# A product in three parts instead of one in plain fp32: the input times Ws in a recurrent kernel

## The chip, the cores and the metric

One NeuronCore of a Trainium2 chip runs the whole program. The metric is the device time of one execution in microseconds; the median of three runs is given. TensorE (PE) does the matrix products, VectorE (DVE), ScalarE (ACT) and GpSimd (POOL) the rest, SyncE (SP) issues most transfers.

## The reference, cut to what matters

Four layers are added to x (16 sequences, 512 steps, 512 features) one after another. The change touches the first; the second sets the pace.

```
# layer 0: conv, two projections, a scan over time
conv = conv_b + sum(x_pad[:, k:k + L] * conv_w[k] for k in range(16))
proj = conv @ Wp + bp                     # 512 x 128
B_t, C_t = softplus(proj[..., :64]), tanh(proj[..., 64:])
u = x @ Ws + bs                           # 512 x 64
state = decay * state + dt * B_t * u      # each step
x = x + (C_t * state) @ Wo + bo
# layer 1: an LSTM of 512 steps, hidden size 512
a = x_t @ Wx + b + h @ Wh                 # 512 x 2048 each
c = f * c + i * g;  h = o * tanh(c)
x = x + h
# layers 2 and 3: 16 experts with a gate, then a mask from a cumulated softmax
```

## The kernel before, in words

The kernel has three phases. The first, recur_phase, runs layers 0 and 1 together and scatters the mixed rows for layer 2; expert_phase and finish_phase do the rest and are not touched.

The first phase works on tiles of 16 time steps for all 16 sequences (LTILE = 256 columns); there are NLT = 32 tiles, and 512 steps in all. The function tiles (L185) writes the first four and last four tiles out and puts those between into a hardware loop of eight tiles a turn. Each engine has its own function tile(n, pair, four, ahead), which goes through the 16 steps st and does, in each, its part of the LSTM step and then one or more pieces of work for another tile. Which piece stands in which step is written by hand in constants (L179 to L183). There is no planner.

In a step TensorE first finishes the recurrent product with the second half of h (recur, L431: 16 columns of h for each 32-column part of the array, plain fp32, recorded at L436 as 64 matmuls in all with the half that stands before the next step). Then comes input_products (L420), the product of the next tile's input with Wx, in three single-pass products for each of four k (split_products, L919 to L921: high with high, high with low, low with high). In certain steps there follows more: project (L363, the projection with Wp, recorded at L372) in steps 1 and 9, turn_rows (L410, recorded at L417) in steps 6 and 13, inputs (L375, the product with Ws, recorded at L384, in two halves) in steps 7 and 14, outputs (L397, recorded at L406 and L407) in steps 10 and 11. Last, TensorE waits for the first half of the new h and issues recur for it. A plain fp32 product stands as two matmuls in the records, one in fp32r as one.

VectorE in a step: turn (L760, recorded at L762) transposes the gates of each half, add_inputs (L765, L767) adds the input product, new_cell (L771) and new_hidden (L782, L784) make cell and h, with ScalarE's tanh (L633, L634, L636) between. Pieces of the convolution of tile n + 3 (L678) are strewn between. After them stand, in this order, state_part (the scan of tile n + 2 in steps 4 to 8: add_soft L682, drive_of L686, scan L694, gate_state L704, split_state L713), add_block (L722), split_low (L743), mix_in (L750, recorded at L756, in steps 5 and 10) and keep_x2 (L736, L740, in steps 7 and 15).

ScalarE, after the tanh of a step: keep_inputs (L546, L548), the softplus of tile n + 2 (L516, L527) in steps 2 and 3, state_high (L531: L535, L536) in step 8, split_high (L538, L542) in steps 12 and 13, weigh_last (L551, L560) in steps 4 and 9, keep_rows (L564, L572) in steps 7 and 14. GpSimd scatters the kept rows (L322). SP loads a window half for tile n + 4 once the convolution of tile n + 3 has read it and once the product with Ws has (L218 to L224).

The product with Ws for tile m = n + 3 is read by drive_of (L689) in step 5 of the next tile, which adds bs, multiplies by B_t and turns the order of the axes. Its result sits in PSUM bank 5, partitions 0 to 63.

Of the kernel before, what the change touches and what calls it, by code (L numbers as in the profile page):

```python
# [20 lines left out]
F32 = mybir.dt.float32  # L21
# [6 lines left out]
P = 128  # L28
# [13 lines left out]
E = 16  # L42
# [60 lines left out]
def recur_phase(nc, ctx, ins, carve, banks, keep, first, x2_d, slot_d, rows_d, y_d):  # L103
# [16 lines left out]
    x1_hi, x1_lo = ([carve(KD, LTILE, dt=F32R) for _ in range(2)] for _ in range(2))  # L120
    stream = [carve(KD, B, 1 + LSTEPS) for _ in range(4)]
    zeros = carve(ZROWS * D, at=carve.last - 4 * KD * (B + LTILE))
    hist = carve(KD, LSTEPS * B)
    mix, rows = carve(KD, P), carve(D)
    wp, ws = carve(KD, 2 * N_STATE), carve(KD, N_STATE)
    wo_pair, wo_rest = carve(D, dt=F32R), carve(D, dt=F32R)
# [6 lines left out]
    c_gate, z_relu, z_abs = [carve(LTILE)[0:N_STATE] for _ in range(3)]  # L133
    drive, state = carve(B, LSTEPS)[0:N_STATE], carve(B, LSTEPS)[0:N_STATE]
    y = carve(LTILE)[0:N_STATE]
# [14 lines left out]
    expert_no, slot_base, onehot, segment, count = (carve(E, SEG, at=at + 2048 + 4096 * i) for i in range(5))  # L150
    window1 = carve(KD, WIN, at=at + 2048 + 4096 * 5)

    gate_ps, xw_ps = banks[0:2], banks[2:4]
    conv_ps = [banks[2 + k // 2][:, k % 2 * LTILE:(k % 2 + 1) * LTILE] for k in range(KD)]
    proj_ps, u_ps = banks[4][:, 0:LTILE], banks[5][0:N_STATE, 0:LTILE]
    out_ps, rows_ps, psum_off = banks[6:8], banks[7], banks[7]

# [11 lines left out]
             "xw_summed", "xw_ready", "x2_done", "halo_ready", "share_ready", "weighed", "mixed",  # L169
             "rows_turned", "rows_ready", "index_ready", "diag_ready", "conv1_summed", "conv1_ready", "scattered", "pool_passed", "sp_passed", "center_landed"]  # L170
    s = {n: ctx.enter_context(nc.semaphore("rc_" + n)) for n in names}
# [7 lines left out]
    CONV_AT = [[0, 5, 10, 15, 18, 21, 24, 28, 32], [0, 5, 10, 13, 17, 20, 23, 27, 32]]  # L179
    PROJECT_AT, INPUTS_AT, PROJECT_NEXT_AT, OUTPUTS_AT = 1, (7, 14), 9, (10, 11)  # L180
    SOFT_AT, SCAN_AT, BLOCK_AT, SPLIT_AT, KEEP_X2_AT = 2, 4, (11, 12), (12, 13), (7, 15)
# [13 lines left out]
    def later(n, first):  # L195

        return not (isinstance(n, int) and n < first)

    def by_vector(m):
# [9 lines left out]
    with nc.Block() as block:  # L209
# [150 lines left out]
        def _(pe):  # L360
# [14 lines left out]
            def inputs(m, q):  # L375
# [10 lines left out]
                last.then_inc(s["u_part"], 1)  # L386

            def convolve1(k):

                pe.wait_ge(s["window1_landed"][k // 2], 16)  # L390
                for i in range(TAPS):
                    pe.wait_ge(s["diag_ready"], TAPS * k + i + 1)
                    last = mm(conv_ps[k], diag[:, TAPS * k + i, :], window1[:, k, i * B:i * B + LTILE],
                              start=i == 0, stop=i == TAPS - 1)
                last.then_inc(s["conv1_summed"], 1)
# [84 lines left out]
            def tile(n, pair, four, ahead):  # L480
                for st in range(LSTEPS):
# [14 lines left out]
                    if ahead >= 3 and st in INPUTS_AT:  # L496
                        inputs(n + 3, INPUTS_AT.index(st))
                    if ahead >= 2 and st in OUTPUTS_AT:
# [14 lines left out]
        def _(act):  # L513
# [17 lines left out]
            def state_high(m):  # L531
                act.wait_ge(s["y_made"], m + 1)
                if later(m, 1):
                    act.wait_ge(s["out_done"], 2 * m)
                a(y_pair[0:N_STATE], y, ACT.Copy).then_inc(s["y_high_ready"], 1)  # L535
                a(y_high[0:N_STATE], y, ACT.Copy).then_inc(s["y_high_ready"], 1)  # L536

            def split_high(m, four, q):  # L538
# [7 lines left out]
            def keep_inputs(m, par, q):  # L546
                act.wait_ge(s["xw_summed"], NBLK * m + q + 1)
                a(xw[par][:, :, q, :], xw_ps[q % 2][:, 0:LTILE].rearrange("p (b t) -> p t b", b=B), ACT.Identity,  # L548
                  bias=bias[:, q:q + 1], scale=0.5).then_inc(s["xw_ready"], 1)
# [31 lines left out]
            act.wait_ge(s["rest_zeroed"], 2)  # L581
            a(y_high[N_STATE:], ones[N_STATE:], ACT.Copy).then_inc(s["y_ones"], 1)
            a(wo_pair, wo, ACT.Copy, scale=2.0).then_inc(s["wo_high"], 1)
            a(wo_rest[N_STATE:], bo_rows[N_STATE:], ACT.Copy, scale=2.0).then_inc(s["wo_high"], 1)
# [43 lines left out]
            def tile(n, pair, four, ahead):  # L628
                for st in range(LSTEPS):
# [7 lines left out]
                    if ahead >= 1:  # L637
                        keep_inputs(n + 1, (four + 1) % 2, st)
                    if ahead >= 2 and st == SOFT_AT:
                        soft_first(n + 2)  # L640
# [18 lines left out]
        def _(dve):  # L659
# [26 lines left out]
            def drive_of(m):  # L686
                dve.wait_ge(s["bt_ready"], m + 1)
                dve.wait_ge(s["u_part"], 2 * m + 2)
                v.scalar_tensor_tensor(out=drive.rearrange("p b t -> p t b"),  # L689
                                       in0=u_ps.rearrange("p (t b) -> p t b", b=B),  # L690
                                       scalar=bs, in1=z_relu.rearrange("p (t b) -> p t b", b=B), op0=ALU.add,
                                       op1=ALU.mult).then_inc(s["drive_ready"], 1)
# [11 lines left out]
            def gate_state(m):  # L704
                dve.wait_ge(s["state_ready"], m + 1)
                dve.wait_ge(s["gate_c_ready"], m + 1)
                if later(m, 1):
                    dve.wait_ge(s["y_high_ready"], 2 * m)
                v.scalar_tensor_tensor(out=y.rearrange("p (b t) -> p b t", b=B), in0=state, scalar=delta,
                                       in1=c_gate.rearrange("p (t b) -> p b t", b=B), op0=ALU.mult,  # L710
                                       op1=ALU.mult).then_inc(s["y_made"], 1)
# [6 lines left out]
            def state_part(m, i):  # L718

                (add_soft, drive_of, scan, gate_state, split_state)[i](m)  # L720

            def add_block(m, pair, four, q):  # L722
                dve.wait_ge(s["center_landed"], 16 * (m + 1))
                dve.wait_ge(s["out_done"], 2 * m + q + 1)
                if q == 0 and isinstance(m, int) and m == 2:
                    dve.wait_ge(s["zero_stored"], 16 * (E * CAP // (ZROWS * P) + 1))
                if q == 0 and later(m, 4):
                    dve.wait_ge(s["x2_stored"][four % 2], 16 * (pair - 1))
                    dve.wait_ge(s["mixed"], 2 * KD * (m - 3))
                    dve.wait_ge(s["halo_ready"], m - 2)  # L730
# [92 lines left out]

            dve.wait_ge(s["small_landed"], small_loads)
            dve.wait_ge(s["wo_high"], 2)
            v.scalar_tensor_tensor(out=wo_rest[0:N_STATE], in0=wo[0:N_STATE], scalar=2.0,
# [50 lines left out]
            def tile(n, pair, four, ahead):  # L877
                for st in range(LSTEPS):
# [18 lines left out]
                    if last > first:  # L897
                        convolve(n + 3, q, first + 2, last)
                    if ahead >= 2 and SCAN_AT <= st < SCAN_AT + 5:
                        state_part(n + 2, st - SCAN_AT)  # L900
# [631 lines left out]
```

## Time and profile before

| what | value |
|---|---|
| median of 3 runs | 4065.67 us (4064.42 to 4066.13) |
| the profiled execution, its own time | 4065.98 us |
| its span, first to last instruction | 4064.0 us |
| mean granted TensorE clock | 0.989 |
| TensorE matmul busy | 3882.5 us, 96% of the span |
| TensorE weight loads busy | 2553.4 us, 63% |
| VectorE busy | 3026.2 us, 74% |
| ScalarE busy | 1700.8 us, 42% |
| GpSimd busy | 302.9 us, 7% |
| matmuls at L436 (recurrent product) | 32768, 1870.8 us busy |
| matmuls at L384 (input with Ws) | 256, 69.4 us busy |

A busy share is an average over the whole span. Matmuls overlap in the records, so the distance from the start of one to the start of the next says more than the duration of one. For work that repeats in steps, the timeline of one step is the view to read: what starts when, and behind whose idle time.

### The profile page before, as it was taken

How to read it: one execution, taken by the hardware profiler on the slowest of the kernel's cores; microseconds unless marked ns; L12 is line 12 of the kernel's file. 1: busy time of each engine (PE TensorE's matmuls, PEld its weight loads, DVE VectorE, ACT ScalarE, POOL GpSimd, SP SyncE).
4: the chain of work that ended last, by engine and by line, in shares of the span. 5: the costliest groups of instructions: out<-in, count | busy, mean ns of one | idle time of the engine just before them, and what ended most of it. 6: DMA issues, size and time to landing. Idle time of an engine off the chain costs nothing. (4 is left out here: it accounts for less than half of the span.)

```text
span 4064.0 us, 112079 instructions
## 1 busy us (share of the span) xinstructions
PE 3882.5 (96%) x44162; PEld 2553.4 (63%) x44162; DVE 3026.2 (74%) x9889; ACT 1700.8 (42%) x5364; POOL 302.9 (7%) x346
## 2 busy tenths in 40 slices
PE   7999999999999999999999999999879999999896
PEld 6566666666656666665666666666457777778453
DVE  8788888888878888887888888876555555554598
ACT  5344333333433333333433333333334444444475
POOL 2000000000000000000000000000000000000354
PEclk9999999999999999999999999999989999999998
DMA  5411111112111111121111111210134554454573
GB/s 214 116 28 28 28 35 28 33 30 38 28 28 27 35 28 33 30 38 28 27 28 35 28 28 33 38 20 12 56 103 170 186 191 170 165 187 173 210 276 138
DMA packets 421658, 317.35 MB, mean 78 GB/s; under 512 B 298169, under 2 KB 331449, under 8 KB 418084
## 3 DMA queue, kind: packets, MB, share of 16 engines
q1 hardware_dynamic: 399440, 234.57, 21.8%
q0 software_dynamic: 17696, 66.79, 4.2%
q10 hardware_dynamic: 4020, 9.10, 0.6%
q8 instruction: 339, 5.55, 0.6%
q14 instruction: 163, 1.34, 0.1%
HBM read 210.03 MB, written 100.70 MB: 76 GB/s over the span
## 5 line engine op out<-in xcount | busy, mean ns | idle before, releaser
L436 PE MATMUL bank<-buf,buf 128*16 128x256 f32 x32768 | 1870.8, 380 | 61.6 <-DVE buf L784 50.4
L436 PEld LDWEIGHTS bank<-buf,buf 128*16 128x16 f32 x32768 | 905.2, 97 | 882.1 <-DVE buf L784 77.3
L919 PE MATMUL bank<-buf,buf 128*128 128x256 f32 (+1 forms) x3072 | 1039.5, 338 | 2.7 <-DVE buf L1218 1.5
L920 PE MATMUL bank<-buf,buf 128*128 128x256 f32 (+1 forms) x3072 | 980.9, 319 | 0.0
L921 PE MATMUL bank<-buf,buf 128*128 128x256 f32 (+1 forms) x3072 | 980.3, 319 | 0.0
L678 DVE SCALAR_TENSOR_TENSOR buf<-buf,buf,buf 128x256 f32<-128x256 f32 x1860 | 845.7, 480 | 0.8 <-issue 0.8
L762 DVE STREAM_TRANSPOSE buf<-bank 128x256 f32<-128x256 f32 x1024 | 459.3, 449 | 452.5 <-PE bank L436 412.5
L633 ACT ACTIVATE buf<-buf 128x96 f32<-128x96 f32 x1024 | 290.5, 284 | 1128.2 <-DVE buf L767 1127.9
L919 PEld LDWEIGHTS bank<-buf,buf 128*128 128x128 f32 x3072 | 581.1, 189 | 254.8 <-issue 210.9
L921 PEld LDWEIGHTS bank<-buf,buf 128*128 128x128 f32 x3072 | 583.4, 190 | 44.1
L920 PEld LDWEIGHTS bank<-buf,buf 128*128 128x128 f32 x3072 | 584.2, 190 | 41.2
L636 ACT ACTIVATE buf<-buf 128x32 f32<-128x32 f32 x1024 | 235.2, 230 | 637.3 <-DVE buf L779 637.3
L767 DVE SCALAR_TENSOR_TENSOR buf<-buf,buf 128x128 f32<-128x128 f32 x1024 | 294.7, 288 | 21.1 <-DVE buf L762 1.4
L322 POOL DMA_INDIRECT expert_in_scratch<-buf,buf x63 | 80.0, 1270 | 2413.9 <-ACT buf L572 2371.0
L548 ACT ACTIVATE buf<-bank,buf 128x256 f32<-128x256 f32 x512 | 234.3, 458 | 14.0 <-PE bank L921 14.0
L784 DVE SCALAR_TENSOR_TENSOR buf<-buf,buf 128x32 f32<-128x32 f32 x1024 | 193.4, 189 | 62.6 <-ACT buf L636 14.2
L779 DVE SCALAR_TENSOR_TENSOR buf<-buf,buf 128x32 f32<-128x32 f32 x1024 | 196.3, 192 | 35.9 <-DVE buf L776 0.6
L1006 PE MATMUL bank<-buf,buf 128*128 128x512 f32 x512 | 222.2, 592 | 0.0
L634 ACT ACTIVATE buf<-buf 128x32 f32<-128x32 f32 x1024 | 218.4, 213 | 0.0
L1223 DVE SCALAR_TENSOR_TENSOR buf<-buf,buf,buf 128x512 f32<-128x512 f32 x64 | 48.0, 750 | 205.4 <-ACT buf L1178 205.4
L773 DVE SCALAR_TENSOR_TENSOR buf<-buf,buf 128x32 f32<-128x32 f32 x1024 | 175.7, 172 | 17.8 <-ACT buf L633 14.7
L776 DVE SCALAR_TENSOR_TENSOR buf<-buf,buf 128x32 f32<-128x32 f32 x1024 | 188.3, 184 | 0.0
(145 smaller groups left out, 2909.4 us busy)
## 6 DMA issues: line engine op xcount, KB each, us to landing
buf<-in_wk SPq DMA_DIRECT2D x16, 2048.0 KB, 10.7
buf<-in_wv SPq DMA_DIRECT2D x16, 2048.0 KB, 9.4
buf<-x_scratch SPq DMA_DIRECT2D x32, 1024.0 KB, 7.7
buf<-in_xT SPq DMA_DIRECT2D x62, 496.0 KB, 3.8
buf<-in_xB SPq DMA_DIRECT2D x32, 512.0 KB, 3.7
expert_in_scratch<-buf POOLq DMA_DIRECT2D x16, 1024.0 KB, 23.6
x_scratch<-buf SPq DMA_DIRECT2D x32, 512.0 KB, 9.4
buf<-expert_in_scratch SPq DMA_DIRECT2D x16, 1024.0 KB, 12.5
```

Of the source, the lines that this page charges most:

```text
L436: last = mm(gate_ps[hf][32 * j:32 * j + B, 0:HCOLS], hist[:, k, at_step(slot_at)], wh[:, k, j * GCOLS + hf * HCOLS:j * GCOLS + (hf + 1) * ...
L548: a(xw[par][:, :, q, :], xw_ps[q % 2][:, 0:LTILE].rearrange("p (b t) -> p t b", b=B), ACT.Identity, bias=bias[:, q:q + 1], scale=0.5).then ...
L633: a(gate[hf], pre[hf][:, 0:6, :], ACT.Tanh, scale=0.5).then_inc(s["ifo_ready"][hf], 1)
L634: a(gcand[hf], pre[hf][:, 6:8, :], ACT.Tanh).then_inc(s["g_ready"][hf], 1)
L636: a(tanh_c[hf], cell[hf], ACT.Tanh, scale=0.5).then_inc(s["tc_ready"][hf], 1)
L678: v.scalar_tensor_tensor(out=conv[:, k, :], in0=src, scalar=taps[:, k, i:i + 1], in1=conv[:, k, :], op0=ALU.mult, op1=ALU.add).then_inc(s[ ...
L762: v.transpose(turned_g[hf].rearrange("p g b -> p (g b)"), gate_ps[hf][:, 0:HCOLS])\
L767: v.scalar_tensor_tensor(out=pre[hf], in0=turned_g[hf][:, :, 0:B], scalar=0.5, in1=xw[par][:, st, 8 * hf:8 * hf + 8, :], op0=ALU.mult, op1 ...
L919: nc.tensor.matmul(out, left[0], right[0], start=first, stop=False)
L920: nc.tensor.matmul(out, left[0], right[1], start=False, stop=False)
L921: return nc.tensor.matmul(out, left[1], right[0], start=False, stop=last)
L1006: last = self.nc.tensor.matmul(self.r_ps[m % 2][:, 0:T], self.wr[:, k, m * P:(m + 1) * P], self.xr[i % self.XR_RING][:, k, :], start=k == ...
```

## The change

Ws is split once into a high part that fp32r holds and the rest, and both stand side by side in ws_pack (128 columns). For tiles 3 to 31 the input of a tile is split in the same way: ScalarE copies a half of it to fp32r (inputs_high, steps 4 and 8), and VectorE subtracts that from the input (inputs_low, steps 5 and 9). TensorE then runs, for each of the four k, one product of the pair with the high input (128 columns, into 128 partitions of bank 5) and one of the high part of Ws with the low input (64 columns, added to partitions 0 to 63). The first half stays in step 7, the second moves from step 14 to step 10, ahead of the output products. ScalarE adds bs to partitions 64 to 127 and leaves the sum in y (keep_u_low, step 11). drive_of adds PSUM's partitions 0 to 63 to it and then multiplies, two instructions where one stood. The split input takes no new memory: it lies in the stream buffer that add_block fills in step 11, which now waits for both halves of the product. For tile 3's input, made in tile 0, it lies in the buffer of mix and rows. Tiles 0 to 2 keep the old product.

```diff
+    xs_at = [carve.last - 4 * KD * B * (1 + LSTEPS) * (3 - i) for i in range(4)]
...
-    wp, ws = carve(KD, 2 * N_STATE), carve(KD, N_STATE)
+    xs_first = carve.last - 4 * KD * P
+    wp, ws_pack = carve(KD, 2 * N_STATE), carve(KD, 2 * N_STATE, dt=F32R)
...
+    ws = carve(KD, N_STATE, at=carve.last + 4 * KD * WIN)
+    xs = [(carve(2, LTILE, dt=F32R, at=i), carve(2, LTILE, dt=F32R, at=i + 8 * LTILE)) for i in xs_at + [xs_first]]
...
+    u_pair, u_low = banks[5][:, 0:LTILE], banks[5][N_STATE:2 * N_STATE, 0:LTILE]
...
-    PROJECT_AT, INPUTS_AT, PROJECT_NEXT_AT, OUTPUTS_AT = 1, (7, 14), 9, (10, 11)
+    PROJECT_AT, INPUTS_AT, PROJECT_NEXT_AT, OUTPUTS_AT = 1, (7, 10), 9, (10, 11)
+    XS_HIGH_AT, XS_LOW_AT, U_LOW_AT = (4, 8), (5, 9), 11
...
+    def xs_of(n, four):
+
+        return xs[4] if isinstance(n, int) and n == 0 else xs[(four + 2) % 4]
...
+            def packed_inputs(n, four, q):
+                m = n + 3
+                high, low = xs_of(n, four)
+                pe.wait_ge(s["xs_ready"], 2 * n + q + 1)
+                if q == 0:
+                    pe.wait_ge(s["ws_ready"], 1)
+                    pe.wait_ge(s["drive_ready"], m)
+                for k in (2 * q, 2 * q + 1):
+                    left = [(ws_pack[:, k, :], high[:, k - 2 * q, :], u_pair),
+                            (ws_pack[:, k, 0:N_STATE], low[:, k - 2 * q, :], u_ps)]
+                    for i in (0, 1) if k < KD - 1 else (1, 0):
+                        last = mm(left[i][2], left[i][0], left[i][1], start=k == 0 and i == 0,
+                                  stop=k == KD - 1 and i == 0, skip_group_check=True)
                 last.then_inc(s["u_part"], 1)
...
                     if ahead >= 3 and st in INPUTS_AT:
-                        inputs(n + 3, INPUTS_AT.index(st))
+                        packed_inputs(n, four, INPUTS_AT.index(st))
...
+            def inputs_high(n, pair, four, q):
+                if q == 1:
+                    act.wait_ge(s["u_part"], 2 * (n + 3) + 1)
+                elif later(n, 2):
+                    act.wait_ge(s["x2_stored"][four % 2], 16 * pair)
+                    act.wait_ge(s["mixed"], 2 * KD * (n - 1))
+                    act.wait_ge(s["halo_ready"], n)
+                elif isinstance(n, int) and n == 1:
+                    act.wait_ge(s["zero_stored"], 16 * (E * CAP // (ZROWS * P) + 1))
+                act.wait_ge(s["window_landed"][q], 16 * (n + 3))
+                a(xs_of(n, four)[0], window[:, two(q), HALO:], ACT.Copy).then_inc(s["xs_high"], 1)
+
+            def keep_u_low(n):
+                act.wait_ge(s["u_part"], 2 * (n + 3) + 2)
+                act.wait_ge(s["y_ready"], n + 3)
+                a(y, u_low, ACT.Identity, bias=bs).then_inc(s["u_low_ready"], 1)
...
+            a(ws_pack[:, :, 0:N_STATE], ws, ACT.Copy).then_inc(s["ws_high"], 1)
...
             def drive_of(m):
                 dve.wait_ge(s["bt_ready"], m + 1)
+                if later(m, 3):
+                    dve.wait_ge(s["u_low_ready"], m - 2)
+                    v.tensor_tensor(y, u_ps, y, ALU.add).then_inc(s["u_ready"], 1)
+                    dve.wait_ge(s["u_ready"], m - 2)
+                    v.tensor_tensor(drive.rearrange("p b t -> p t b"), y.rearrange("p (t b) -> p t b", b=B),
+                                    z_relu.rearrange("p (t b) -> p t b", b=B), ALU.mult).then_inc(s["drive_ready"], 1)
+                    return
...
+            def inputs_low(n, four, q):
+                high, low = xs_of(n, four)
+                dve.wait_ge(s["xs_high"], 2 * n + q + 1)
+                v.tensor_tensor(low, window[:, two(q), HALO:], high.bitcast(F32), ALU.subtract)\
+                    .then_inc(s["xs_ready"], 1)
...
+                if q == 0 and later(m, 2) and not (isinstance(m, int) and m == NLT - 1):
+                    dve.wait_ge(s["u_part"], 2 * m + 4)
...
+            dve.wait_ge(s["ws_high"], 1)
+            v.tensor_tensor(ws_pack[:, :, N_STATE:], ws, ws_pack[:, :, 0:N_STATE].bitcast(F32),
+                            ALU.subtract).then_inc(s["ws_ready"], 1)
...
+                    if ahead >= 3 and st in XS_LOW_AT:
+                        inputs_low(n, four, XS_LOW_AT.index(st))
```

inputs_low stands behind the step's pieces of the convolution and ahead of state_part; inputs_high and keep_u_low stand behind keep_inputs and ahead of the rest of ScalarE's step. add_block's new wait is the one on u_part.

## Rows read from the trace of the kernel before

**Rows 1.** Windows view: us, each engine's busy us (count), clock, DMA share, GB/s

```profile
95.00:2980.00 2885.00, 2818.70 (x39687) 1765.19 (x39684) 2283.81 (x8620) 1112.67 (x4214) 103.05 (x157) 1.00 0.17 34
```

**Rows 2.** Timeline, VectorE, tile 10, steps 5 to 10: start, us, operation [idle before <-releaser]

```profile
1031.05 0.45 DVE L762 STREAM_TRANSPOSE buf<-bank 128x256 f32<-128x256 f32 x1 [0.85 <-PE bank L436]
...
1033.06 0.19 DVE L784 SCALAR_TENSOR_TENSOR buf<-buf,buf 128x32 f32<-128x32 f32 x1
...
1035.39 1.11 DVE L756 SCALAR_TENSOR_TENSOR buf<-buf,buf,buf 128x128 f32<-128x128 f32 x4
1036.43 0.43 DVE L762 STREAM_TRANSPOSE buf<-bank 128x256 f32<-128x256 f32 x1
...
1038.38 0.19 DVE L784 SCALAR_TENSOR_TENSOR buf<-buf,buf 128x32 f32<-128x32 f32 x1
...
1040.62 0.23 DVE L697 SCALAR_TENSOR_TENSOR buf<-buf,buf,buf 64x16 f32<-64x16 f32 x1
1040.88 0.68 DVE L700 TENSOR_TENSOR_SCAN buf<-buf,buf 64x256 f32<-64x256 f32 x1
1041.89 0.45 DVE L762 STREAM_TRANSPOSE buf<-bank 128x256 f32<-128x256 f32 x1 [0.32 <-PE bank L436]
...
1059.38 0.45 DVE L762 STREAM_TRANSPOSE buf<-bank 128x256 f32<-128x256 f32 x1 [1.35 <-PE bank L436]
```

**Rows 3.** Timeline, TensorE's matmuls, tile 10, parts of steps 6, 8, 9 and 14

```profile
1039.04 0.41 PE L436 MATMUL bank<-buf,buf 128*16 128x256 f32 x4
...
1048.83 0.39 PE L919 MATMUL bank<-buf,buf 128*128 128x256 f32 x1
1049.05 0.28 PE L920 MATMUL bank<-buf,buf 128*128 128x256 f32 x1
...
1055.45 0.28 PE L921 MATMUL bank<-buf,buf 128*128 128x256 f32 x1
1055.57 1.03 PE L372 MATMUL bank<-buf,buf 128*128 128x256 f32 x4
1056.53 0.41 PE L436 MATMUL bank<-buf,buf 128*16 128x256 f32 x4
...
1083.72 0.28 PE L921 MATMUL bank<-buf,buf 128*128 128x256 f32 x1
1083.93 1.08 PE L384 MATMUL bank<-buf,buf 128*64 128x256 f32 x4
1084.94 3.65 PE L436 MATMUL bank<-buf,buf 128*16 128x256 f32 x64
```

**Rows 4.** Timeline, VectorE and GpSimd, tile 10, steps 14 and 15

```profile
1081.59 0.45 DVE L762 STREAM_TRANSPOSE buf<-bank 128x256 f32<-128x256 f32 x1 [1.11 <-PE bank L436]
...
1086.60 0.98 POOL L322 DMA_INDIRECT expert_in_scratch<-buf,buf  x1 [35.18 <-ACT buf L572]
...
1088.02 0.45 DVE L762 STREAM_TRANSPOSE buf<-bank 128x256 f32<-128x256 f32 x1 [1.50 <-PE bank L436]
...
1093.57 0.43 DVE L762 STREAM_TRANSPOSE buf<-bank 128x256 f32<-128x256 f32 x1
```

**Rows 5.** Timeline, tile 29 (no product with Ws, no convolution), steps 14 and 15

```profile
2802.30 0.45 DVE L762 STREAM_TRANSPOSE buf<-bank 128x256 f32<-128x256 f32 x1 [1.75 <-PE bank L436]
...
2807.09 0.98 POOL L322 DMA_INDIRECT expert_in_scratch<-buf,buf  x1 [34.79 <-ACT buf L572]
2807.50 0.45 DVE L762 STREAM_TRANSPOSE buf<-bank 128x256 f32<-128x256 f32 x1 [1.30 <-PE bank L436]
...
2809.66 0.19 DVE L784 SCALAR_TENSOR_TENSOR buf<-buf,buf 128x32 f32<-128x32 f32 x1
```

**Rows 6.** Groups by line: busy us, mean ns | idle before

```profile
L745 DVE TENSOR_TENSOR buf<-buf,buf 128x512 fp32r<-128x512 f32 x64 | 43.5, 682 | 0.1
L542 ACT ACTIVATE buf<-buf 128x512 fp32r<-128x512 f32 x64 | 39.6, 620 | 4.6 <-DVE buf L731 4.6
L684 DVE TENSOR_TENSOR buf<-buf,buf 64x256 f32<-64x256 f32 x32 | 13.1, 410 | 0.1
```

More of the change, by code:

```diff
@@ L133, in recur_phase @@
     c_gate, z_relu, z_abs = [carve(LTILE)[0:N_STATE] for _ in range(3)]
-    drive, state = carve(B, LSTEPS)[0:N_STATE], carve(B, LSTEPS)[0:N_STATE]
+    drive = carve(B, LSTEPS, at=carve.last)[0:N_STATE]
+    state = carve(B, LSTEPS)[0:N_STATE]
     y = carve(LTILE)[0:N_STATE]
@@ L169, in recur_phase @@
              "xw_summed", "xw_ready", "x2_done", "halo_ready", "share_ready", "weighed", "mixed",
-             "rows_turned", "rows_ready", "index_ready", "diag_ready", "conv1_summed", "conv1_ready", "scattered", "pool_passed", "sp_passed", "center_landed"]
+             "rows_turned", "rows_ready", "index_ready", "diag_ready", "ws_high", "ws_ready", "xs_high", "xs_ready", "u_low_ready", "u_ready", "conv1_summed", "conv1_ready", "scattered", "pool_passed", "sp_passed", "center_landed"]
     s = {n: ctx.enter_context(nc.semaphore("rc_" + n)) for n in names}
@@ L386, in inputs @@
                 last.then_inc(s["u_part"], 1)
+            def packed_inputs(n, four, q):
[11 more added lines that the diff above has]
+                                  stop=k == KD - 1 and i == 0, skip_group_check=True)
+                last.then_inc(s["u_part"], 1)
             def convolve1(k):
@@ L638, in tile @@
                         keep_inputs(n + 1, (four + 1) % 2, st)
+                    if ahead >= 3 and st in XS_HIGH_AT:
+                        inputs_high(n, pair, four, XS_HIGH_AT.index(st))
+                    if ahead >= 3 and st == U_LOW_AT:
+                        keep_u_low(n)
                     if ahead >= 2 and st == SOFT_AT:
@@ L708, in gate_state @@
                     dve.wait_ge(s["y_high_ready"], 2 * m)
+                if later(m, 3):
+                    dve.wait_ge(s["drive_ready"], m + 1)
                 v.scalar_tensor_tensor(out=y.rearrange("p (b t) -> p b t", b=B), in0=state, scalar=delta,
```

## The prediction

> **What bounds the kernel now.** The stretches of the windows view come first: 2885 us of the span, from 95 to 2980 us, are the recurrence of 512 steps (32 tiles of 16), with TensorE busy for 98% of it at a granted clock of 1.00, which is the 2.4 GHz level [rows 1]. The input's product with Ws lies in this stretch alone, twice in each tile. Next come the timelines of one step. A step goes from VectorE's first transpose (L762) to the next one. In it run two things side by side. One is the chain transpose, add, tanh, cell, tanh, new hidden state (L784). The other is TensorE's filler: twelve input products (L919 to L921) and whatever else that step carries. TensorE can start the first half of the next recurrent product (L436) only when the filler is issued and the first half of h is there. In step 5 h was ready 2.20 us after the transpose (1033.06 + 0.19 - 1031.05) [rows 2]. From the start of L436 to the next transpose it is 2.85 us (1039.04 to 1041.89) [rows 2, 3]. A step without extras lasts 5.20 (the late tile's step 14) [rows 5], so its L436 starts 2.35 after the transpose, 0.15 behind h: the filler sets it, by a little. So extra TensorE work in a step is paid in full, and VectorE's work is free until the next transpose comes late.
>
> The count of busy VectorE time does not tell where it is full. The idle time ahead of L762 does: 0.85 us before step 5, none before step 6 (it starts 1036.43 with no wait shown), 0.32 before step 7 [rows 2], none before step 0 of the next tile [rows 4]. Step 5's VectorE is therefore already a bound; the change puts more there.
>
> **The change part by part.** Sizes are for tile 10, which begins at 1003.7 us; tiles 1 to 28 have the same steps, apart from a few at loop turns.
>
> *One switch of the array.* L384 loads 64 columns, its neighbours 128 or 16. From the last L921 to L384 it is 0.21 us, from the last L921 to L372 (128 columns, also plain fp32) only 0.12; so 0.09 is waiting for the switch [rows 3]. The four L384 instructions take 1.01 until L436, the four L372 0.96: 0.05 more, a weight load of 64 columns that nothing covers. After 16 columns, the first L919 is followed by L920 after 0.22 us, where 0.12 is the usual distance: 0.10 for an uncovered load of 128 columns [rows 3]. A switch thus costs 0.09 plus 0.05 (into 64 columns) or 0.10 (into 128). The new code goes back and forth between 128 columns (the pair) and 64 (high part of Ws with low input). 64 to 128 is not in this trace: its bounds are 0 and, by 16 to 128, 0.19; I take 0.19, since the two directions that can be compared at 128 both pay. The Trainium skill, page TensorEngine Tiling (Array Packing), section Key Properties, says that changing the tiling mode drains TensorE; it speaks against this change, and by it both directions pay, as in my sum. The Trainium skill, page TensorE: Matmul & The Clock Gate, section LDWEIGHTS, gives a load as its columns divided by 1.2, in ns; its estimate is 53 and 107 ns, and the trace agrees with 0.05 and 0.10.
>
> *Step 7, first half.* From the last L921 to L436 now 1.22 us (1083.72 to 1084.94 shows the same sequence in step 14) [rows 3]. After: 0.12 to the pair, 0.21 to the low run, then 0.12 + 0.05 + 0.09 = 0.26, 0.12 + 0.10 + 0.09 = 0.31, and 0.26 again to L436: 1.16. Gain 0.06 instead of the 0.53 that four runs at 0.12 would give.
>
> *Step 14, second half taken out.* The step falls from 6.43 us (1081.59 to 1088.02) [rows 4] to the 5.20 of the late tile's step 14, 2802.30 to 2807.50 [rows 5]. That is 1.01 of L384 and 0.22 by which the transpose of step 15 starts later than 2.85 after L436 (3.08) although VectorE is idle for 1.50. GpSimd's scatter ends just before (1086.60 + 0.98) [rows 4]. In the late tile the same scatter starts at 2807.09, runs across the transpose, and the transpose is on time, but h then comes 2.35 us after it (2809.66 + 0.19 - 2807.50) instead of 2.20: 0.15 appears one link later [rows 5]. Step 15 is bound by VectorE (transpose at 1093.57 with no wait), so there I add 0.15, and allow 0.04 since its second transpose no longer follows at once. Together 1.23 - 0.19 = 1.04 gained; the bounds are 0.97 (the 1.01 less 0.04) and 1.23.
>
> *Step 10, second half put in.* Pair, low, low, pair, and then the output products, which are 128 wide: 0.12 + 0.21 + 0.17 + 0.21 + 0.22 = 0.93 from the last L921 where now 0.12: 0.81 lost, in full, because step 10 is bound by TensorE. Without switch costs it would be 0.48.
>
> *VectorE in step 5.* A subtraction of 128x512 (as L745, 0.68) and an addition of 64x256 (as L684, 0.41) come in [rows 6]; the multiplication replaces L689 one for one. Successive instructions overlap by 0.07 to 0.08 (L756 ends at 1036.50, L762 starts at 1036.43), which leaves 0.60; a dependent one follows 0.03 after the end (L697 to L700: 0.26 for 0.23) [rows 2], which makes 0.44. The transpose of step 6 moves from 1036.43 to 1037.47. Then h is ready 2.14 us later (1038.38 + 0.19 - 1036.43) and L436 some 0.05 after that (allowed, a little over the 0.03 inside one engine): 1039.66 instead of 1039.04 [rows 2, 3]. Step 6's own extra filler hides 0.42 of the 1.04; 0.62 is lost. The next transpose would be due at 1042.51, and VectorE's own work (5.05 us a step there) ends at 1042.52, so nothing more. Bounds: 0.5 and 0.8, if the PSUM operand or the new waits make the addition longer.
>
> *At no cost.* ScalarE's copies of 128x512 (0.62 as L542 [rows 6]) in steps 4 and 8 and of 64x256 in step 11: what hides them is ScalarE's idle time: it is busy for 1113 us of the 2885 [rows 1], and the copies stand behind a step's last tanh. If that cover were gone, each would cost up to its 0.6. In step 8 the copy stands ahead of L535, whose result L715 needs as VectorE's last work of the step; should it come late there, a part of the copy's 0.6 would be lost, which I leave to the upper end. VectorE's subtraction in step 9 is 0.60 and falls before an idle time of 1.35 us [rows 2]. The new wait of add_block on both product halves is behind the output products it awaits anyway. TensorE's waits for the low parts (made in steps 5 and 9, used in 7 and 10) are long met. On SP, the loads of a window half also wait for the convolution's last read, at the ends of steps 7 and 15, so the earlier product moves no DMA; GpSimd issues what it did. The 29 tiles that hold the change are 0 to 28. Tile 0 has no scatter and keeps the old multiplication: -0.06 + 0.81 - 1.01 = -0.26. Splitting Ws once at the start adds a copy and a subtraction of 128x256, 0 to 1 us: I take 0.5.
>
> **Sum.** 0.62 - 0.06 - 1.04 + 0.81 = +0.33 a tile, times 28 = +9.2, -0.26, +0.5: +9.5 us on the profiled execution of 4065.98 (span 4064.0), 4075.5. The median of the three runs is 0.3 lower: 4075.
>
> **The rivals.** *Switches are free for these runs* (single-pass products hide load and wait): step 7 gains 0.53, step 10 loses 0.48, so 0.62 - 0.53 - 1.04 + 0.48 = -0.47 a tile, -13.2, tile 0 -1.05, start +0.5: 4052, faster. My sum holds 0.80 for five switches of the new runs (1.16 - 0.69 and 0.81 - 0.48), 0.16 each; the change is level with before when they cost 0.09 each (0.33 less), and below that this rival decides. For it: no run of fp32r at 64 columns is in the trace. Against it: L384 itself, and 16 columns on both sides. *Scatter's delay vanishes* with nothing in step 15: +0.18 a tile, 4071, no difference that can be told. For it: the late tile carries no convolution in that step, so its VectorE stands otherwise; against it: the 0.15 of that tile [rows 5]. *The delay stays where it is*, step 14 gains 1.01 and step 15 changes little: +0.36 a tile, 4076, close to the forecast. *Everything new is dearer*: five switches of 0.05 more each, step 5 at 0.8: 0.43 a tile more, 4087. That the change fails to cut work is half true in the forecast itself: the first half gains 0.06.
>
> **How the numbers follow.** This kernel's measurement tells about 0.2%, 8.1 us, from no change, so the bounds are 4057.5 and 4073.8. Forecast 0.38 and the delay that stays 0.08, both slower but near the bound, the dearer one 0.06, the vanishing delay 0.33, free switches 0.15. Small errors in sizes move the forecast over the bound about as often as the vanishing delay the other way. So slower 0.50, same 0.34, faster 0.16. The range takes in the free switches at 4052 and stops short of the dearest case, at 4085.
>
> **What would show it.** Step 5 plus 6 longer by 0.62 with h, not TensorE, ending the wait of L436 in step 6; step 7 unchanged within 0.1; step 10 at 6.5 us; step 14 at 5.2; distances of 0.21 to 0.31 between the new runs. If these are 0.12, the first rival is right; if step 14 stays over 5.4, scatter's delay did not go.

## The result, and the profile after

The change makes the kernel faster by 11.6 us: 4054.77 us median (10 runs) against 4066.39, a ratio of 0.9973 with a 95% interval of 0.9964 to 0.9982. One of the ten runs of the kernel before took 13753 us; without it that median is 4066.22. The forecast was 4075, slower by 0.2%. What came is close to the first rival, switches that are free for these runs (4052).

The windows view of the changed kernel, over the recurrence (us, then busy us and count of TensorE, weight loads, VectorE, ScalarE, GpSimd, then clock, DMA share, GB/s):

```profile
95.00:2967.00 2872.00, 2791.12 (x39687) 1764.31 (x39685) 2325.05 (x8707) 1160.72 (x4301) 103.13 (x157) 1.00 0.18 34
```

This answers to [rows 1]. The stretch is 13 us shorter, VectorE is busy for 41 us more and ScalarE for 48 more. TensorE's granted clock is the same 1.00. From the first transpose of the first step to that of the last it was 2874.24 us before and 2860.96 after, so the 13 us are all there (in the profiled executions; the medians differ by 11.6).

A table by step follows. Each number is a median over tiles 4 to 27 of the distance between first transposes, worked out from the starts of that instruction in both traces.

| steps | before | after | difference | forecast |
|---|---|---|---|---|
| 0 to 4 | 27.36 | 27.36 | 0.00 | 0 |
| 5 and 6 | 10.84 | 11.44 | +0.61 | +0.62 |
| 7 and 8 | 11.42 | 10.86 | -0.56 | -0.06 |
| 9 | 6.08 | 6.08 | 0.00 | 0 |
| 10 and 11 | 11.36 | 11.83 | +0.47 | +0.81 |
| 12 and 13 | 10.85 | 10.85 | 0.00 | 0 |
| 14 and 15 | 12.01 | 11.12 | -0.89 | -1.04 |
| tile | 89.90 | 89.53 | -0.37 | +0.33 |

TensorE's matmuls in steps 7 and 10 of tile 10 (L991, L432 and L462 are the lines that were L921, L406 and L436; L410 is the new product). These answer to [rows 3]:

```profile
1039.74 0.28 PE L991 MATMUL bank<-buf,buf 128*128 128x256 f32 x1
1039.86 0.63 PE L410 MATMUL bank<-buf,buf 128*128 128x256 f32 x4
1040.41 0.41 PE L462 MATMUL bank<-buf,buf 128*16 128x256 f32 x4
...
1056.68 0.28 PE L991 MATMUL bank<-buf,buf 128*128 128x256 f32 x1
1056.80 0.64 PE L410 MATMUL bank<-buf,buf 128*128 128x256 f32 x4
1057.27 0.29 PE L432 MATMUL bank<-buf,buf 128*128 128x256 f32 x1
```

The line x4 merges both shapes under the first one's name; the groups by shape tell them apart:

```profile
L410 PE MATMUL bank<-buf,buf 128*128 128x256 f32 x116 | 31.1, 280 | 0.0
L410 PE MATMUL bank<-buf,buf 128*64 128x256 f32 x116 | 26.3, 278 | 0.0
```

So half of the new products do load 64 columns, and yet all four of a half run 0.12 us apart: from the last L991 to the recurrent product it is 0.67 us in step 7 (1.22 before, 1.16 forecast, 0.69 by the rival), and in step 10 it is 0.59 to the output product (0.93 forecast). The switches that the forecast priced at 0.80 us a tile (three in step 7, two in step 10) do not show.

VectorE in steps 5 and 6, to be held against [rows 2]:

```profile
1030.03 0.69 DVE L782 TENSOR_TENSOR buf<-buf,buf 128x512 fp32r<-128x512 f32 x1
1030.63 0.41 DVE L738 TENSOR_TENSOR buf<-bank,buf 64x256 f32<-64x256 f32 x1
1031.07 0.59 DVE L740 TENSOR_TENSOR buf<-buf,buf 64x256 f32<-64x256 f32 x1
1031.51 1.11 DVE L821 SCALAR_TENSOR_TENSOR buf<-buf,buf,buf 128x128 f32<-128x128 f32 x4
1032.54 0.44 DVE L827 STREAM_TRANSPOSE buf<-bank 128x256 f32<-128x256 f32 x1
...
1037.62 0.42 DVE L827 STREAM_TRANSPOSE buf<-bank 128x256 f32<-128x256 f32 x1
```

The subtraction takes 0.60 until the next start, the addition 0.44, both as worked out. The transposes of step 6 and of step 7 come with no idle time before them: VectorE sets both. The timeline of TensorE says the same of step 6; its recurrent product now waits for h:

```profile
1034.74 0.41 PE L462 MATMUL bank<-buf,buf 128*16 128x256 f32 x4 [0.52 <-DVE buf L849]
```

Steps 14 and 15, VectorE and then GpSimd, answer to [rows 4]:

```profile
1077.22 0.45 DVE L827 STREAM_TRANSPOSE buf<-bank 128x256 f32<-128x256 f32 x1 [1.11 <-PE bank L462]
...
1082.42 0.45 DVE L827 STREAM_TRANSPOSE buf<-bank 128x256 f32<-128x256 f32 x1 [0.26 <-PE bank L462]
1082.90 0.29 DVE L832 SCALAR_TENSOR_TENSOR buf<-buf,buf 128x128 f32<-128x128 f32 x1
1083.58 0.45 DVE L827 STREAM_TRANSPOSE buf<-bank 128x256 f32<-128x256 f32 x1 [0.38 <-PE bank L462]
...
1088.33 0.43 DVE L827 STREAM_TRANSPOSE buf<-bank 128x256 f32<-128x256 f32 x1
```

```profile
1082.24 0.98 POOL L333 DMA_INDIRECT expert_in_scratch<-buf,buf  x1 [35.05 <-ACT buf L615]
```

Step 14 lasts 5.20, as in the late tile. But the second transpose of step 15 comes 1.16 us after the first, where 0.86 is usual, although VectorE is idle for 0.38 before it. GpSimd's issue of the scatter has ended at 1083.22, just before. The delay has moved from the first transpose to the second, and it is larger than in [rows 5]: the first half of h in step 15 comes 2.51 us after the transpose (median). In steps with no such delay it is 2.20, so the delay is 0.31 and not 0.15. Before the change it was 2.15 in step 15, since the second transpose there followed at once, so the step loses 0.36 in all.

### The profile page after: what moved, and what is told of

Same layout as the page of the kernel before. It is cut to its first block and busy times, and to the rows that moved or that the text cites. A ratio compares the mean times of both kernels' runs of the same rounds, so it can differ in the third digit from the quotient of the medians.

```text
span 4051.1 us, 112512 instructions
## 1 busy us (share of the span) xinstructions
PE 3852.9 (95%) x44162; PEld 2551.2 (63%) x44162; DVE 3067.8 (76%) x9977; ACT 1748.6 (43%) x5452; POOL 302.8 (7%) x346
## 5 line engine op out<-in xcount | busy, mean ns | idle before, releaser
L462 PE MATMUL bank<-buf,buf 128*16 128x256 f32 x32768 | 1873.1, 380 | 76.1 <-DVE buf L849 65.2
L462 PEld LDWEIGHTS bank<-buf,buf 128*16 128x16 f32 x32768 | 906.0, 97 | 886.1 <-DVE buf L849 100.0
L991 PE MATMUL bank<-buf,buf 128*128 128x256 f32 (+1 forms) x3072 | 980.3, 319 | 0.0
L991 PEld LDWEIGHTS bank<-buf,buf 128*128 128x128 f32 x3072 | 582.7, 190 | 44.1
L849 DVE SCALAR_TENSOR_TENSOR buf<-buf,buf 128x32 f32<-128x32 f32 x1024 | 193.5, 189 | 62.1 <-ACT buf L680 14.2
```

The source lines that it names most:

```text
L462: last = mm(gate_ps[hf][32 * j:32 * j + B, 0:HCOLS], hist[:, k, at_step(slot_at)], wh[:, k, j * GCOLS + hf * HCOLS:j * GCOLS + (hf + 1) * ...
L991: return nc.tensor.matmul(out, left[1], right[0], start=False, stop=last)
```

## The experiments

Theory A: the cost of a switch belongs to plain fp32 products with at most 64 weight columns; products in fp32r with 64 columns run like those with 128. Rivals: only the way into 64 columns costs; or it is the turn from single-pass to plain fp32 products. Beside it, account V (what VectorE's two new instructions in step 5 cost) and theory S (the delay after a scatter). All kernels ran beside the kernel before; ratios are against that.

**The old product with 128 columns.** In the kernel before, Ws stands twice side by side, so that the product L384 has 128 weight columns.

```diff
-    wp, ws = carve(KD, 2 * N_STATE), carve(KD, N_STATE)
+    wp, ws = carve(KD, 2 * N_STATE), carve(KD, 2 * N_STATE)
-        (conv_b, ins["conv_b"]), (wp, ins["Wp"]), (ws, ins["Ws"]), (wo[0:N_STATE], ins["Wo"]),
+        (conv_b, ins["conv_b"]), (wp, ins["Wp"]), (ws[:, :, 0:N_STATE], ins["Ws"]), (ws[:, :, N_STATE:], ins["Ws"]), (wo[0:N_STATE], ins["Wo"]),
-                    last = mm(u_ps, ws[:, k, :], (window1 if second else window)[:, k, HALO:], start=k == 0,
+                    last = mm(u_wide, ws[:, k, :], (window1 if second else window)[:, k, HALO:], start=k == 0,
```

(u_wide is bank 5 with all 128 partitions; drive moves onto z_abs, as in the change, to make room.)

> The kernel before, with Ws loaded twice side by side, so that its plain fp32 product has 128 weight columns and 128 output partitions; the upper half of the result is not used. Theory A (the wait of 0.09 us and the uncovered load of 0.05 belong to a plain fp32 product with 64 columns or fewer, for which the array is divided): from the last single-pass product to this one 0.12 us instead of 0.21, step 7 shorter by 0.14, 6.21 to 6.07. Rival B (they belong to any change between single-pass and plain fp32 products of these operands): step 7 stays 6.21. For step 14: if the delay after the scatter lasts until 0.44 us after GpSimd's issue ends, step 14 stays at 6.44 and the whole gains 4 us; if it is a fixed 0.24 us, step 14 falls to 6.31 and the whole gains 8.

Measured: ratio 0.9989 (0.9979 to 0.9998), 4061.25 us. The first transposes of steps 7 and 8 in its timeline:

```profile
1041.32 0.45 DVE L764 STREAM_TRANSPOSE buf<-bank 128x256 f32<-128x256 f32 x1 [0.32 <-PE bank L438]
...
1047.39 0.45 DVE L764 STREAM_TRANSPOSE buf<-bank 128x256 f32<-128x256 f32 x1 [0.24 <-PE bank L438]
```

Step 7 lasts 6.07 (median 6.08 against 6.21). More columns, and 0.14 us less: the price is not that of plain fp32 beside single-pass products, and it goes when the columns are 128. Step 14 falls from 6.45 to 6.36, between the two forecasts; the transpose of step 15, due 0.14 earlier, comes only 0.09 earlier. It starts 0.36 us after the end of GpSimd's issue (median over tiles 4 to 27), where it was 0.44 in the kernel before. So neither account of the delay given there, a fixed 0.24 or until 0.44 after the issue, is right.

**The low run in plain fp32, with 64 and with 128 columns.** Two kernels from the changed one, each with one edit. The second adds a product that the reference does not ask for, that of both low parts.

```diff
-                            (ws_pack[:, k, 0:N_STATE], low[:, k - 2 * q, :], u_ps)]
+                            (ws_pack[:, k, 0:N_STATE].bitcast(F32), low[:, k - 2 * q, :].bitcast(F32), u_ps)]
```

> The changed kernel, with the product of Ws's high part and the low input in plain fp32 with 64 columns instead of fp32r; all else is the same. Theory A: the switches that the prediction priced are now there. Distance pair to low run 0.21 us, second record of the last low run to the next pair or to the recurrent product 0.31, pair after a low run 0.10 longer. Step 7 longer than with 128 columns in plain fp32 (the next run) by 0.48, step 10 by 0.34. Rival (only the change into 64 columns costs, the way back to 128 is free): step 7 longer by about 0.28, step 10 by 0.14. Rival B (single-pass and plain fp32 in turn costs whatever the columns): both runs are alike.

```diff
-                            (ws_pack[:, k, 0:N_STATE], low[:, k - 2 * q, :], u_ps)]
+                            (ws_pack[:, k, :].bitcast(F32), low[:, k - 2 * q, :].bitcast(F32), u_pair)]
```

> The changed kernel, with that product in plain fp32 with all 128 columns of the pair, added to all 128 partitions (which adds the product of both low parts). Theory A: no switches; only 0.31 us more for each of the four low runs than after the change, some 0.6 in step 7 and 0.6 in step 10, about 36 us in all. Rival B: as much as the run before it.

Measured, one run each: 4117.64 and 4094.53 us, so the second is 40 us over the changed kernel (36 expected). The argument rests on the distances inside the traces. Step 7 of tile 10 in TensorE's timeline, first with 64 columns:

```profile
1061.25 0.28 PE L991 MATMUL bank<-buf,buf 128*128 128x256 f32 x1
1061.37 1.75 PE L410 MATMUL bank<-buf,buf 128*128 128x256 f32 x6
1063.04 0.41 PE L462 MATMUL bank<-buf,buf 128*16 128x256 f32 x4
```

then with 128:

```profile
1053.37 0.28 PE L991 MATMUL bank<-buf,buf 128*128 128x256 f32 x1
1053.49 1.26 PE L410 MATMUL bank<-buf,buf 128*128 128x256 f32 x6
1054.68 0.62 PE L462 MATMUL bank<-buf,buf 128*16 128x256 f32 x8
```

From the last L991 to L462 it is 1.79 and 1.31 us, and 0.67 in the changed kernel. The difference of 0.48 stands for three switches: two into 64 columns (0.14 each) and one back to 128 (0.19). The fourth turn, into the 16 columns of L462, costs the same from 64 as from 128 (0.31 from the record before it in both). So the forecast's prices come out in both directions; in step 10 the medians differ by 0.32 (0.34 expected). The groups by shape of the first kernel show the cover of the pair's weight load gone too:

```profile
L410 PE MATMUL bank<-buf,buf 128*64 128x256 f32 x232 | 68.7, 398 | 0.0
L410 PE MATMUL bank<-buf,buf 128*128 128x256 f32 x116 | 38.5, 332 | 0.0
```

The pair's product has a mean of 332 ns here and 280 ns in the changed kernel. So the prices were right, and the way back from 64 to 128 columns costs as much as taken (0.19). They hold for plain fp32 and not for fp32r with the same 64 columns at the same places. Theory A stands, its rivals fall. Why fp32r with 64 columns pays nothing is not shown.

**One part alone: the second half moved, in plain fp32.**

```diff
-    PROJECT_AT, INPUTS_AT, PROJECT_NEXT_AT, OUTPUTS_AT = 1, (7, 14), 9, (10, 11)
+    PROJECT_AT, INPUTS_AT, PROJECT_NEXT_AT, OUTPUTS_AT = 1, (7, 10), 9, (10, 11)
```

> The kernel before, with only the second half of the product with Ws moved from step 14 to step 10, in plain fp32 as before. My account: step 14 falls from 6.44 to 5.19, step 15 grows by 0.36 (the delay after the scatter now meets the second transpose), step 10 grows by 1.20 (1.01 of the product and 0.19 for the way back to 128 columns). Together +0.3 a tile, +8 us or 0.2%. If the way back were free, step 10 grows by 1.0 and the whole is +3 us.

Measured: ratio 1.0028 (1.0018 to 1.0038), 4076.31 us. Step 10 of tile 10, TensorE:

```profile
1065.00 0.28 PE L921 MATMUL bank<-buf,buf 128*128 128x256 f32 x1
1065.21 1.08 PE L384 MATMUL bank<-buf,buf 128*64 128x256 f32 x4
1066.22 0.39 PE L406 MATMUL bank<-buf,buf 128*128 128x256 f32 x1
1066.44 0.28 PE L407 MATMUL bank<-buf,buf 97*128 97x256 f32 x1
```

The way back is plain in L406 to L407: 0.22 instead of 0.12. Step 10 grows by 1.20, step 14 falls by 1.25, step 15 grows by 0.36, all as the account has it; the whole is 11 us slower (8 expected). The move alone loses; it pays only with the cheap product.

**The first half split earlier.** The changed kernel with:

```diff
-    XS_HIGH_AT, XS_LOW_AT, U_LOW_AT = (4, 8), (5, 9), 11
+    XS_HIGH_AT, XS_LOW_AT, U_LOW_AT = (1, 8), (3, 9), 11
```

> The changed kernel, with the first half of the input split in steps 1 (ScalarE) and 3 (VectorE) instead of 4 and 5. My account of step 5: VectorE's two new instructions there make 1.04 us, of which TensorE's own filler in step 6 hides 0.42, and the subtraction (0.60) is what is paid. So steps 5 and 6 together fall from 11.44 to 10.84 us, step 3 stays at 5.2 (VectorE is idle for 1.69 before step 4), and the whole gains 17 us over the changed kernel, to about 4038. Rival (the longer steps come from waits on the new semaphores or from the addition's PSUM operand): they stay above 11.2.

Measured: ratio 0.9930 (0.9914 to 0.9947), 4039.30 us, 15.5 under the changed kernel (17 expected; the recurrence itself is 16.2 shorter). VectorE in step 5 of tile 10:

```profile
1026.35 0.41 DVE L738 TENSOR_TENSOR buf<-bank,buf 64x256 f32<-64x256 f32 x1
1026.80 0.58 DVE L740 TENSOR_TENSOR buf<-buf,buf 64x256 f32<-64x256 f32 x1
1027.23 1.11 DVE L821 SCALAR_TENSOR_TENSOR buf<-buf,buf,buf 128x128 f32<-128x128 f32 x4
1028.27 0.43 DVE L827 STREAM_TRANSPOSE buf<-bank 128x256 f32<-128x256 f32 x1
```

Steps 5 and 6 together fall from 11.44 to 10.84 us (medians), the 10.84 of before. The addition stays in step 5 and still costs nothing: it is 0.44, and TensorE's own filler in step 6 hides 0.42. In step 3 the subtraction disappears in idle time; 0.67 us of it are left before the transpose of step 4, where the trace of the changed kernel has 1.27 (the expectation's 1.69 is wrong):

```profile
1015.39 0.69 DVE L782 TENSOR_TENSOR buf<-buf,buf 128x512 fp32r<-128x512 f32 x1
1016.74 0.45 DVE L827 STREAM_TRANSPOSE buf<-bank 128x256 f32<-128x256 f32 x1 [0.67 <-PE bank L462]
```

Account V stands: the 0.60 of the subtraction was what was paid, and neither the waits nor the addition's PSUM operand had a part in it.

**The scatter moved by a step**, after and before the change:

```diff
-    SCALE_AT, MIX_AT, TURN_AT, ROWS_AT = (4, 9), (5, 10), (6, 13), (7, 14)
+    SCALE_AT, MIX_AT, TURN_AT, ROWS_AT = (4, 9), (5, 10), (6, 13), (7, 15)
```

> The changed kernel, with the second copy of mixed rows, and with it the scatter that it releases, in step 15 instead of 14. Theory S (VectorE's next instruction that waits for another engine is held until about 0.4 us after GpSimd's scatter issue ends, if VectorE is idle then): the scatter's issue now falls beside VectorE's long addition at the end of step 15, as it does in step 7, and delays nothing; h in step 15 comes after 2.15 us instead of 2.51, the step falls from 5.92 to 5.59, 9 us in all. Rival (step 15's late h has another cause, the moved product): step 15 stays at 5.9.

> The kernel before, with the same copy and scatter in step 15. Theory S: the transpose of step 15 comes 2.85 us after the recurrent product's start and not 3.10, step 14 falls from 6.44 to 6.20, step 15 goes from 5.56 to 5.59; 6 us in all. Rival: no change in step 14.

Measured: 4049.03 us, ratio 0.9955 (0.9939 to 0.9972), for the changed kernel so edited, 5.7 under it (9 expected); 4065.70 us, ratio 0.9998 (0.9988 to 1.0007), for the kernel before so edited, 0.8 under it (6 expected). By steps both did what theory S says. After the change, h (its first half) in step 15 comes at 2.20 instead of 2.51 and the step falls from 5.92 to 5.61. VectorE in the edited changed kernel, and GpSimd's issue:

```profile
1081.09 0.45 DVE L827 STREAM_TRANSPOSE buf<-bank 128x256 f32<-128x256 f32 x1 [0.26 <-PE bank L462]
1081.57 0.29 DVE L832 SCALAR_TENSOR_TENSOR buf<-buf,buf 128x128 f32<-128x128 f32 x1
1081.95 0.45 DVE L827 STREAM_TRANSPOSE buf<-bank 128x256 f32<-128x256 f32 x1
```

```profile
1086.10 1.48 POOL L333 DMA_INDIRECT expert_in_scratch<-buf,buf  x1 [40.25 <-ACT buf L615]
```

The second transpose is on time again, 0.86 after the first. TensorE has no part in the delay: its last matmul ends 0.80 us after the first transpose of step 15 both here and in the changed kernel, where the second transpose came at 1.16. Before the change, step 14 falls from 6.45 to 6.20 and the recurrence from 2874.2 to 2869.1 us; after it, the recurrence is 9.2 us shorter. Not all of that reached the whole: from the first transpose of the last step to the end of the span it is 1095.5 us instead of 1090.5, and 1095.3 against 1090.6 after the change.

About half of this is shown. In the kernel before, the last scatter's issue ends 12.56 us after that transpose and the first matmul of expert_phase starts at 21.42; with the copy in step 15 these are 14.98 and 23.84, and after the change they move alike (12.56 and 21.44, then 14.92 and 23.80). So 2.4 us are the later scatter. The other half cannot be laid to it: in kernels that keep the copy in step 14 in the last tiles, the same distance to the end lies between 1090.5 and 1095.0 from one profiled execution to another.

**Both edits.** 

> The changed kernel with both edits, the early split and the copy in step 15. If the two causes are separate the gains add, 26 us under the changed kernel, about 4029, which is 0.9% under the kernel before.

Measured: ratio 0.9923 (0.9906 to 0.9939), 4035.34 us. Steps 5 and 6 at 10.85, step 15 at 5.61: the causes are separate. The recurrence is 25.7 us shorter than the changed kernel's (26 expected). The 6 us missing in the whole are mostly the longer end (1095.3), of which 2.4 are the later scatter and the rest is not explained.

**A version that beats both.** Beside the early split, pieces of the convolution leave step 15, which VectorE bounds. Three kernels ran: with the copy in step 15 (14 in the last two tiles), with it in step 14, and the kernel before with the first one's convolution and copy.

```diff
-    CONV_AT = [[0, 5, 10, 15, 18, 21, 24, 28, 32], [0, 5, 10, 13, 17, 20, 23, 27, 32]]
+    CONV_AT = [[0, 5, 10, 15, 18, 21, 24, 28, 32], [0, 5, 10, 14, 18, 21, 25, 29, 32]]
...
-                    if later(n, 1) and st in ROWS_AT:
-                        keep_rows(n - 1, ROWS_AT.index(st))
+                    rows_at = (7, 14) if isinstance(n, int) and n >= NLT - 2 else (7, 15)
+                    if later(n, 1) and st in rows_at:
+                        keep_rows(n - 1, rows_at.index(st))
```

> The run with the early split and the copy in step 15, with two more edits: two of step 15's five pieces of the convolution move to steps 10 and 13, where VectorE is idle for 1.16 and 1.10 us before the next transpose, and the last two tiles keep the copy of rows in step 14, since the moved copy made the time after the recurrence some 4 us longer. Account: step 15 ceases to be bound by VectorE and falls from 5.61 to 5.21, step 0 grows by 0.07, 9 us in all, and 4 us come back at the end: about 4022. Rival: the scatter's issue, no longer beside VectorE's work in step 15, now ends in step 0 and holds a transpose there: step 0 grows by 0.2 to 0.4 and most of the gain is gone, about 4028 to 4032.

> The same without the move of the copy: it stays in step 14 in all tiles. The late h of step 15 (2.51 us after the transpose) is now paid in full: step 15 lasts 5.41, 6 us more in all than the run beside it, about 4028.

> The kernel before with the moved pieces of the convolution and the copy in step 15 (14 in the last two tiles): what of these gains needs the change? Nothing: step 14 at 6.20, step 15 at 5.21, step 0 at 5.21, 0.53 us a tile, 15 us in all, about 4051. The product's change and its early split are worth the rest: 29 us between this run and the first of the three.

Measured: 4028.98 us, ratio 0.9911 (0.9896 to 0.9926); 4026.50 us, 0.9903 (0.9888 to 0.9918); 4060.93 us, 0.9987 (0.9978 to 0.9996). In the first, step 15 falls to 5.21 as expected, but step 0 grows from 5.13 to 5.45, and the whole is 4029 and not 4022: the rival for it was right. VectorE and GpSimd in its step 0:

```profile
1079.55 0.45 DVE L828 STREAM_TRANSPOSE buf<-bank 128x256 f32<-128x256 f32 x1 [0.29 <-PE bank L462]
1080.10 0.29 DVE L833 SCALAR_TENSOR_TENSOR buf<-buf,buf 128x128 f32<-128x128 f32 x1
1080.76 0.45 DVE L828 STREAM_TRANSPOSE buf<-bank 128x256 f32<-128x256 f32 x1 [0.36 <-PE bank L462]
```

```profile
1079.36 0.97 POOL L333 DMA_INDIRECT expert_in_scratch<-buf,buf  x1 [40.20 <-DVE buf L806]
```

The scatter's issue ends at 1080.33, and the second transpose, due at 1080.41, starts at 1080.76. In the second kernel the delay stays in step 15 (5.43) and step 0 is 5.20, as expected. It was to be 6 us slower than the first and is 2.5 faster; the intervals of the two overlap. This simpler one, 39.4 us under the kernel before by the medians, is the lowest that ran. The third was to gain 15 us and gained 5: its step 14 falls to 6.20 and step 15 to 5.20, but here too the delay goes to step 0, 5.44 instead of 5.21. It shows what needs the change: from it to the first of the three it is 32 us (29 expected).

## Why the prediction was wrong

**The step that failed is the price of one switch of the array**, read from L384 and carried over to runs in fp32r. The size was right for what it was read from. Two switches into 64 columns at 0.14 and one back at 0.19, added to the 1.31 us of the plain fp32 run with 128 columns, make 1.78 for a sequence that measured 1.79. It does not apply to the new runs at all. The forecast noted that no fp32r product with 64 columns was in the trace, and then gave a price of zero, its first rival, a chance of 0.15. The sum itself asked only whether the way from 64 to 128 columns costs, which it does, and not whether the price hangs on the kind of product. The control it used, L372, is plain fp32 in 128 columns beside fp32r; it excludes the kind alone as a cause but not kind and columns together. The Trainium skill, page TensorEngine Tiling (Array Packing), section Key Properties, has the rule that a change of mode drains the engine. The runs with the low product in plain fp32 agree with it (0.48 us for three switches); the fp32r ones fit it only if their 64 columns are no tiling mode, which no view shows directly.

In the sum this is 0.47 in step 7 and 0.33 in step 10. Measured against forecast, steps 7 and 8 gained 0.50 more and 10 and 11 lost 0.34 less.

**Step 5 and 6** were right to 0.02: +0.61 for +0.62, by h and not by TensorE, as the row with L849 shows. It is the largest loss of the change, and the early split shows that 15 us more were to be had without it.

**Step 14** was right: 5.20, a gain of 1.25 with the delay gone from its end. **Step 15** was mis-sized: the delay after the scatter came back with 0.31 instead of the 0.15 of the late tile, and with the 0.05 by which the second transpose no longer follows at once (0.04 allowed) the step lost 0.36, 0.17 a tile more than the 0.19 in the sum. It depends on where the end of the issue falls against the next transpose: in the late tile the second transpose was due 0.29 after it (2807.50 + 0.86 against 2808.07) and here 0.06; in the kernel before, the first one was due 0.21 after it (1084.94 + 2.85 against 1087.58). The nearer it was due, the longer the delay: 0.15, 0.23 and 0.30.

**Step 7 into 8**: VectorE became a little late there (no idle time before step 8, where it had 0.38), because step 7 became shorter by more than that; step 8, 0.10 shorter than before, took it up. The prediction, which had step 7 shorter by 0.06, had no such term.

**At no cost** held: steps 9, 12 and 13 did not move, and the later start of the copy that was L535 delayed nothing. **The start** took 0.18 of its 0.5: the first transpose comes at 99.47 us after and 99.29 before. That difference is not clear of what separates executions: in the other runs it comes at 99.36 to 103.71.

**The rival** gave -0.47 a tile and 4052. Measured is -0.37 for the median tile; the larger delay in step 15 cost 0.17 that the rival did not have, and the rest is within 0.1. Summed, tiles 1 to 28 gain 12.1 us (13.2 by the rival), since some tiles gain more than the median one, and tile 0 gains 1.1, as the rival has it. The chance of 0.15 for it was too low for a price that was taken from another kind of instruction. The range, from 4052, held the 4054.77.

## What to carry to other kernels

A price that a trace shows holds for the kind of instruction it was read from; before it is carried to another data type, the case that it is zero there deserves as much weight as its size. Here, products with few columns cost a switch in plain fp32 and none in fp32r. Where a chain of steps is set by two engines in turn, read the idle time before each step's first instruction: it tells which step can take a piece of work, and moving one 0.6 us piece by two steps (with ScalarE's copy ahead of it) was worth more than the change itself, 15.5 us against 11.6.

## What the runs showed of the hardware

- A plain fp32 product with 64 weight columns between ones of 128 pays, at each switch, 0.09 us of waiting and 0.05 (into 64) or 0.10 (into 128) for an uncovered weight load; in fp32r with the same 64 columns the distance stays at 0.12 us.
- A VectorE instruction that waits for TensorE and is due just after GpSimd has issued an indirect scatter starts late, although VectorE is idle and TensorE's last matmul ends on time (0.80 us after the step's first transpose with the delay and without). In tile 10 it starts 0.44 us after the issue's end before the change (1087.58 to 1088.02), 0.36 after it (1083.22 to 1083.58), and 0.43 in step 0 of the kernel with both edits and the moved convolution (1080.33 to 1080.76). There GpSimd also has a copy of 0.32 us just behind the issue; the first two have none, so the copy is not what the delay needs.
- With the scatter moved beside VectorE's long addition (L805), the issue takes 1.48 us instead of 0.98 and no transpose is late, but there both transposes of the next step start before the issue ends. A firmer case is step 7 of the kernel with the old product in 128 columns: its issue runs beside the same addition for 1.63 us, and the second transpose of step 8 starts on time, 0.29 after the issue's end (1047.97 to 1048.26), earlier than in any delayed case above. What is held up in the delayed cases, the signal or the instruction, no view shows; it stays open.
